# Graph network on one core: attention maxima by scans, 808 chunks, bf16 parts and DVE-weighted sums

## The chip, the cores and the metric

The kernel runs on one core of one Trainium2 chip. The metric is device microseconds of one launch, as the median over several runs; a profiled execution gives the trace and has its own time and span. The engines are PE (matrix products), DVE (vector), ACT (scalar functions and copies), POOL (here gathers, scatters and some vector work) and SP (which issues the plain DMAs).

## The reference

Four graph layers run one after the other on x of shape (3125, 256) and 100,000 directed edges sorted by destination; each layer's result is added to x and layer-normalised. The third layer, attention with H = 8 heads of 32, is the one that the change rewrites:

```python
h = (x @ W.T).reshape(n, H, D)
h_src, h_dst = h[src], h[dst]
alpha = einsum('ehd,hd->eh', h_src, a_src) + einsum('ehd,hd->eh', h_dst, a_dst)
enc = relu(edge_attr @ edge_W.T + edge_b).reshape(-1, H, D)
alpha = alpha + sum(enc * h_dst, axis=-1)
alpha = where(alpha >= 0, alpha, 0.2 * alpha)
amax = segment_max(alpha, dst, n)
ex = exp(alpha - amax[dst])
attn = ex / maximum(segment_sum(ex, dst, n)[dst], 1e-10)
out = segment_sum(h_src * attn[..., None], dst, n) + bias
```

The first layer is two graph convolutions (gather x[src] times a norm, sum by dst, product with weights, relu), the second a tensor-product layer summed by src, the fourth a normalised sum by src.

## The kernel before, in words

The program is a chain of stages with a barrier of all engines (`meet`) between them. Nodes lie in NB = 25 blocks of 128. The first stage ranks the edges and scatters a record of each (source index, destination lane, weight, three attributes) into a table in DRAM, in which edges stand by destination. The table is cut into chunks of 128 edges, one per partition, and a chunk holds edges of one unit only. For the destination side a unit is a quarter block of 32 nodes (`SUB`, `NBD` = 100 units), which with the padding of each unit makes NCD = 880 chunks. Four stages loop over these chunks: the first pass and the second pass of layer 1, and the logits stage and the sums stage of the attention. The third and the fourth layer loop over 832 other chunks (NCS, by source).

In each such loop POOL gathers the 128 source rows of a chunk with an indirect DMA into a ring of slots (24 in the first pass, 12 in the second and in the logits stage), PE multiplies them by one-hot matrices, and DVE adds the product to the block's sums. A gather waits until its slot is free, so POOL runs ahead by as many chunks as there are slots. Each engine executes its own instructions in order; semaphores tie them, and SP's DMAs wait in SP's order.

The attention has a preparation (the product of x with W, per-head products with a_src and a_dst on DVE, the table written to DRAM) and then two loops.

- Logits stage: per chunk PE turns the lanes' one-hots (made by ACT), looks up the destination's row (`L1590`) and encodes the edge's attributes (`L1585`), ACT keeps the relu, DVE multiplies the two (`L1621`), adds the source's logit (`L1623`) and reduces by head (`L1628`). SP stores the gathered row in `rows_spill`. For the maxima, each group of four chunks is spread over 8 heads x 32 nodes with -BIG where the node is another one, by DVE and POOL half each (`masked_part`, `L1501`), PE transposes it (`L1604`), DVE takes the maximum over the edges (`L1656`) and merges it into the unit's running maxima in `small` (`L1664`).
- Sums stage: per chunk PE looks up the maxima by another transposed one-hot (`L1563`, `L1758`), DVE subtracts and clamps, ACT takes the exponential, SP brings the stored rows back, DVE weights the rows of even chunks and POOL those of odd ones (`L1712`), PE sums by the one-hot (`L1769`) and DVE adds to the block (`L1801`).

The order of an engine's work within a loop is written out by offsets, as in DVE's logits loop, where the maximum trails the product by eight chunks:

```python
for n in range(NCD + 21):
    c = n - 9      # product and add
    c = n - 10     # reduction by head
    c = n - 11     # masks, leaky maximum, masked halves
    c = n - 17     # maxima over the edges
    c = n - 21     # merge into the unit's maxima
```

## Time and profile before

| | us |
|---|---|
| median of 3 runs (lowest, highest) | 10139.46 (10114.37, 10154.46) |
| the profiled execution: time, span | 10145.34, 10143.3 |
| busy over the span: PE, DVE, POOL, ACT | 7396.5, 6831.3, 6648.2, 3628.1 |
| mean granted TensorE clock, share of full speed | 0.796 |

A busy time is the time in which an engine executes instructions; a share over the whole span is a mean over stages with different limits, so stages are read one by one. Times in the trace are microseconds from the start of the span; a line number is that of the kernel before.

### The profile page before, as it was taken

To read this page: it belongs to the slowest core of one execution; us is meant where nothing else is said; L and a number is where in the kernel's file an instruction comes from. 1 tells how busy PE (TensorE), PEld (TensorE's weight loads), DVE (VectorE), ACT (ScalarE), POOL (GpSimd) and SP (SyncE) were. 2 spreads that over 40 slices of the span, in tenths; PEclk is the share of its full clock that TensorE was granted. 3 is DMA by queue.
4 is the path that set the end of the run, shared out by engine and by line. 5 is a ranking of instruction groups with operands and counts; after the bars stand their busy time and mean duration, and the time that the engine had idled before them with its cause. 6 is when DMAs were issued, how large, how long until landed. Compare 5 with 4: busy or idle time off the path is not lost. (4 is left out here: it accounts for less than half of the span.)

```text
span 10143.3 us, 138240 instructions
## 1 busy us (share of the span) xinstructions
PE 7396.5 (73%) x31552; PEld 4730.9 (47%) x31552; DVE 6831.3 (67%) x22268; ACT 3628.1 (36%) x10969; POOL 6648.2 (66%) x7181
## 2 busy tenths in 40 slices
PE   4888878824555578877777778477777789968886
PEld 3777754413443333334311115355555578843332
DVE  9999940006777655555699994699999977763334
ACT  1112247721222200000578874355555567710000
POOL 2777777776777667773588882277777744437775
PEclk9777779966777765666799997799999999975555
DMA  3222235524333533334455553244444555523334
GB/s 112 86 82 94 102 105 171 167 71 124 101 101 101 89 102 105 105 105 80 129 169 173 173 172 62 76 143 143 142 143 142 140 142 157 155 82 105 105 105 89
DMA packets 803572, 1204.93 MB, mean 119 GB/s; under 512 B 156923, under 2 KB 647139, under 8 KB 789853
## 3 DMA queue, kind: packets, MB, share of 16 engines
q0 software_dynamic: 256768, 581.35, 23.2%
q1 hardware_dynamic: 546013, 614.73, 18.7%
q8 instruction: 288, 4.72, 0.2%
q14 instruction: 503, 4.12, 0.1%
HBM read 930.46 MB, written 265.07 MB: 118 GB/s over the span
## 5 line engine op out<-in xcount | busy, mean ns | idle before, releaser
L1004 PE MATMUL bank<-big,ring 128*128 128x256 f32 x1760 | 647.4, 545 | 781.7 <-issue 540.3
L1294 PE MATMUL bank<-ring,wts 128*128 128x512 f32 x1664 | 937.7, 648 | 372.0 <-DVE acc L1281 197.2
L1510 POOL DMA_INDIRECT ring<-att_table,rec_d_sb x880 | 837.3, 951 | 545.3 <-DVEq L189 305.2
L925 POOL DMA_INDIRECT big<-x_table,rec_d_sb x880 | 909.3, 1033 | 322.7 <-issue 188.0
L308 POOL DMA_INDIRECT rec_s<-acc,big x784 | 815.4, 1040 | 441.1 <-issue 257.7
L1216 POOL DMA_INDIRECT ring<-y_table,idx_s x832 | 813.9, 978 | 413.8 <-DVEq L189 203.0
L1069 PE MATMUL bank<-ring 128*128 128x256 f32 x1760 | 914.3, 637 | 224.7 <-DMA ring<-h_table,rec_d_sb 175.2
L1042 POOL DMA_INDIRECT ring<-h_table,rec_d_sb x880 | 833.4, 947 | 345.3 <-issue 185.9
L1042 POOL DMA_INDIRECT ring<-scaled_table,idx_s x832 | 787.5, 947 | 354.5 <-issue 198.0
L1876 PE MATMUL bank<-ring 128*128 128x256 f32 x1664 | 879.6, 642 | 190.5 <-DMA ring<-scaled_table,idx_s 85.7
L308 POOL DMA_INDIRECT rec_d<-x_res,big x784 | 763.5, 974 | 260.0 <-issue 260.0
L1004 PEld LDWEIGHTS bank<-big,ring 128*128 128x128 f32 x1760 | 483.1, 285 | 945.8 <-issue 847.5
L1237 ACT ACTIVATE ring<-ring,big 128x64 f32<-128x64 f32 x2496 | 680.3, 335 | 253.4 <-DVE ring L1259 226.5
L1069 PEld LDWEIGHTS bank<-ring 128*128 128x128 f32 x1760 | 412.0, 284 | 726.6 <-DMA ring<-h_table,rec_d_sb 698.5
L1294 PEld LDWEIGHTS bank<-ring,wts 128*128 128x128 f32 x1664 | 253.4, 191 | 1055.7 <-POOL ring L1208 479.2
L1061 DVE TENSOR_TENSOR acc<-acc,bank 128x256 f32 x880 | 370.2, 421 | 529.5 <-PE bank L1069 486.6
L1876 PEld LDWEIGHTS bank<-ring 128*128 128x128 f32 x1664 | 395.6, 289 | 674.2 <-DVE ring L1858 361.1
L1590 PE MATMUL bank<-big,ring 128*128 x1760 | 580.9, 413 | 69.4 <-DVE ring L1623 64.6
L1712 POOL TENSOR_TENSOR ring<-acc,ring 128x256 f32<-128x256 f32 x440 | 314.1, 733 | 450.5 <-ACT ring L1739 450.5
L1559 ACT ACTIVATE ring<-bank 128x256 f32<-128x256 f32 x880 | 338.9, 385 | 655.6 <-PE bank L1585 546.4
L447 PE MATMUL bank<-big,wts 128*128 128x25 f32 x3136 | 476.8, 311 | 124.6 <-issue 121.6
L1585 PE MATMUL bank<-acc,ring 128*128 128x256 f32 x1760 | 561.2, 402 | 0.0
(271 smaller groups left out, 17532.5 us busy)
## 6 DMA issues: line engine op xcount, KB each, us to landing
rows_spill<-ring SPq DMA_DIRECT2D x880, 128.0 KB, 1.9
acc<-rows_spill SPq DMA_DIRECT2D x880, 128.0 KB, 2.2
weights_dram<-acc SPq DMA_DIRECT2D x104, 1024.0 KB
ring<-weights_dram SPq DMA_DIRECT2D x832, 128.0 KB, 2.3
ring<-key_dram SPq DMA_DIRECT2D x98, 1024.0 KB
big<-x_table,rec_d_sb POOLq DMA_INDIRECT x880, 2.8
ring<-h_table,rec_d_sb POOLq DMA_INDIRECT x880, 2.8
ring<-att_table,rec_d_sb POOLq DMA_INDIRECT x880, 3.0
```

What stands on the lines that cost most here:

```text
L308: g.indirect_dma_start(out=table, out_offset=bass.IndirectOffsetOnAxis(ap=row_of[k][:, j:j + 1], axis=0), in_=stage[:, j, :], in_offset=No ...
L925: g.indirect_dma_start(out=xg[:, c % RG, :], out_offset=None, in_=x_table, in_offset=bass.IndirectOffsetOnAxis(ap=recd3i[:, c, D_IDX:D_IDX ...
L1004: pe.matmul(ps[c % 8][:, 0:D], onehot[:, c % 8, :], xg[:, c % RG, 0:D], start=True, stop=True).then_inc(summed.s, 1)
L1042: g.indirect_dma_start(out=slot[:, c % ring_len, :], out_offset=None, in_=table, in_offset=bass.IndirectOffsetOnAxis(ap=index(c), axis=0)) ...
L1069: pe.matmul(ps[c % 8][:, 0:D], hot4[:, c % 4, :], hg[:, c % R2, :], start=True, stop=True).then_inc(summed.s, 1)
L1216: g.indirect_dma_start(out=yg[:, n % RY, MUL:], out_offset=None, in_=y_table, in_offset=bass.IndirectOffsetOnAxis(ap=idx_s[:, n:n + 1], ax ...
L1237: ins = a.mul(dots[:, c % 2, d * MUL:(d + 1) * MUL], y[:, (1 + d) * MUL:(2 + d) * MUL], recs3[:, c, S_SH + 1 + d:S_SH + 2 + d])
L1294: pe.matmul(ps[6 + u % 2], oh1[c // 4 % 2][:, c % 4, :], mid[:, c % 2, 0:512], start=(c % GS == 0), stop=(c % GS == GS - 1)).then_inc(summ ...
L1510: g.indirect_dma_start(out=ag[:, n % R3, :], out_offset=None, in_=att_table, in_offset=bass.IndirectOffsetOnAxis(ap=recd3i[:, n, D_IDX:D_I ...
L1585: pe.matmul(ps[4 + c % 2][:, 0:D], rec_t2[:, (c // 16) % 2, :], wexp[:, c % 16, :], start=True, stop=True).then_inc(enc_done.s, 1)
L1590: pe.matmul(ps[1 + c % 3][:, 0:TW], oh2_t[:, c % 8, :], big[:, bass.ds(blk.at(c) * TW + h_at, TW)], start=True, stop=True).then_inc(heads_ ...
L1876: pe.matmul(ps[4 + u % 4][:, 0:D], oh4[:, c % 4, :], sg[:, c % R4, :], start=(c % GS == 0), stop=(c % GS == GS - 1)).then_inc(summed.s, 1)
```

## The change

It does four things.

1. Units on the destination side are whole blocks of 128 nodes instead of quarters, so NCD is 808. The record's field for the lane within a quarter becomes the destination's number as a float.
2. In the first pass PE turns four fields of all records (three attributes and the lane), DVE cuts the attributes into three bf16 parts each, and SP stores them edge by edge in DRAM (`ea_dram`, `dl_dram`). The logits stage loads them back for 16 chunks at a time.
3. The maxima: in the logits stage PE multiplies a one-hot that DVE makes from the broadcast lanes by the destination's row in three bf16 parts, and encodes the edges with bf16 parts in one product. After 16 chunks PE transposes their logits (a row is one head of one chunk), and DVE runs a forward and a backward maximum scan along the edges, with an added -BIG wherever the destination changes. What a destination gets from other chunks is carried ahead of the sums stage by two scans over the chunks and 16 adds and maxima per half of the chunks.
4. In the sums stage the maxima are subtracted at once for half of the chunks each, nothing is looked up, DVE weights the rows of every chunk, and POOL only clears the sums.

The preparation of the attention folds a_src and a_dst into the weights, so that one product of width 272 gives rows and logits, and DVE cuts the destination's rows into three parts. The diff, cut to its core:

```diff
-NCD = up((E + (P - 1) * -(-N // SUB)) // P, 16)
+NCD = up((E + (P - 1) * NB) // P, 8)
-            field(stage_d[:, :, D_DL32], dst_i, 0, SUB - 1)
+            v.tensor_copy(stage_d[:, :, D_DST], dst_i)
...
+        def rows_tensor():
+            pe.wait_ge(rec_in.s, 16)
+            for f, where in enumerate(row_fields):
+                for g_i in range(NT):
+                    c0 = last_chunk(g_i)
+                    ins = pe.transpose(ps[2 * f + g_i // 4][:, g_i % 4 * P:(g_i % 4 + 1) * P],
+                                       recd3[:, c0:c0 + P, where], ident)
+                ins.then_inc(rows_turned.s, 1)
+        def rows_vector_parts():
+            for f in range(4):
+                v.wait_ge(rows_turned.s, f + 1)
+                if f >= 2:
+                    v.wait_ge(rows_out[f % 2].s, 16 * 6)
+                for lo, hi, bank in halves:
+                    ins = v.tensor_copy(part[:, 0, lo:hi], bank[:, 0:hi - lo])
+                then_v(ins)
+                if f < 3:
+                    for lo, hi, bank in halves:
+                        ins = v.tensor_tensor(row_left[:, lo:hi], bank[:, 0:hi - lo], part[:, 0, lo:hi], ALU.subtract)
+                    then_v(ins)
+                    then_v(v.tensor_copy(part[:, 1, :], row_left))
+                    then_v(v.tensor_tensor(row_left, row_left, part[:, 1, :], ALU.subtract))
+                    then_v(v.tensor_copy(part[:, 2, :], row_left))
+                v.drain().then_inc(rows_split.s, 1)
...
         def first_vector():
             then_v(v.memset(acc0, 0.0))
+            v.wait_ge(rec_in.s, 16)
+            rows_vector_parts()
         def first_tensor():
+            rows_tensor()
+            pe.wait_ge(rows_split.s, 4)
...
         def logits_sync():
-            for c in range(NCD):
-                sp.wait_ge(gathered.s(c, R3), gathered.n(c, R3))
-                sp.dma_start(rows_spill[c], ag[:, c % R3, 0:D]).then_inc(spill.s(c, R3), 16)
+            for n in range(-16, NCD):
+                if n % 16 == 0:
+                    i = n // 16 + 1
+                    if i < NBT:
+                        if i >= 3:
+                            sp.wait_ge(heads_done.s, heads_done.n(16 * (i - 2)))
+                        sp.dma_start(hot_n[:, i % 3, 0:nc_i * P], dl_dram[16 * i:16 * i + nc_i] ... .to_broadcast([P, nc_i * P]))
+                        if i >= 2:
+                            sp.wait_ge(enc_done.s, enc_done.n(16 * (i - 1)))
+                        for j in range(3):
+                            sp.dma_start(ea_t[i % 2][j * 32:j * 32 + 9, 0:nc_i * P], ea_dram[:, 16 * i:16 * i + nc_i] ...)
+                if n >= 0:
+                    sp.wait_ge(gathered.s(n, R3), gathered.n(n, R3))
+                    sp.dma_start(rows_spill[n], ag[:, n % R3, H:TW]).then_inc(spill.s(n, R3), 16)
         def logits_pool():
-                    for k in (1, 3):
-                        masked_part(g, 4 * i + k).then_inc(masked_g.s, 1)
         def logits_tensor():
+                    if c >= 3:
+                        pe.wait_ge(added_logits.s, added_logits.n(c - 2))
+                    for s in range(3):
+                        ins = pe.matmul(ps[c % 3][:, 0:TW], hot_n[:, i % 3, k * P:(k + 1) * P],
+                                        big_b[:, bass.ds(at + s * TW, TW)], start=(s == 0), stop=(s == 2))
+                    pe.matmul(ps[3 + c % 2][:, 0:D], ea_t[i % 2][0:96, k * P:(k + 1) * P], wexp[0:96, :],
+                              start=True, stop=True).then_inc(enc_done.s, 1)
+                    # after each 16 chunks: transposes of logits, turns and maxima
         def logits_vector():
+            def columns(i):
+                v.wait_ge(hot_in.s(i, 3), hot_in.n(i, 3))
+                v.tensor_scalar(rows_i, rows_i, lane, None, ALU.is_equal).then_inc(hots_made.s, 1)
+            for n in range(NCD + 16):
+                    if c % 16 == 8 and c // 16 + 1 < NBT:
+                        columns(c // 16 + 1)
+                    v.tensor_tensor(prod2[:, c % 2, :], hd[:, 0:D], enc[:, c % 3, :], ALU.mult)
+                    v.tensor_tensor(alpha[:, c, :], hd[:, D:TW], ag[:, c % R3, 0:H], ALU.add)
+                    v.tensor_reduce(reds[:, (c - 1) % 32, :], prod2[:, (c - 1) % 2, :] ..., AX.X, ALU.add)
+                    if n == end + 2:
+                        then_v(v.tensor_tensor(here, here, reds[:, r0:r0 + parts // H, :], ALU.add))
+                        v.scalar_tensor_tensor(out=here, in0=here, scalar=0.2, in1=here, op0=ALU.mult, op1=ALU.max)
+                    if n == end + 8:
+                        v.tensor_tensor_scan(forth[0:parts, :], turns[0:parts, i % 2, 0:P], ps[5][0:parts, 0:P], -BIG,
+                                             ALU.add, ALU.max)
+                        v.tensor_tensor_scan(both[0:parts, i % 2, ::-1], turns[0:parts, i % 2, P:0:-1],
+                                             forth[0:parts, ::-1], -BIG, ALU.add, ALU.max)
...
         def sums_pool():
-            for c in range(1, NCD, 2):
-                weighted_rows(g, c).then_inc(msgs_g.s, 1)
+            g.memset(hsrc, 0.0).then_inc(accs_zeroed.s, 1)
+        def carry_vector():
+            v.tensor_tensor_scan(reach_f, turn_f, fwd, -BIG, ALU.add, ALU.max)
+            then_v(v.tensor_tensor_scan(reach_b[:, ::-1], turn_b[:, ::-1], bwd[:, ::-1], -BIG, ALU.add, ALU.max))
+            for half in range(2):
+                for h in range(H):
+                    for away in (off_first, off_last):
+                        v.wait_ge(carry_spread.s, carry_spread.n(k + 1))
+                        v.tensor_tensor(part[:, k % 2, :], ps[k % 8][:, 0:CH], away[:, cs], ALU.add)
+                        ins = v.tensor_tensor(amax[:, cs, h], amax[:, cs, h], part[:, k % 2, :], ALU.max)
+                        then_v(ins)
+                v.tensor_tensor(alpha[:, cs, :], alpha[:, cs, :], amax[:, cs, :], ALU.subtract).then_inc(lowered.s, 1)
         def sums_vector():
+            for n in range(NCD + 4):
+                    weighted_rows(v, c).then_inc(msgs_v.s, 1)
+                c = n - 4
+                    v.tensor_tensor(here, here, ps[c % 8][:, 0:TW], ALU.add).then_inc(added.s, 1)
```

## Rows read from the trace of the kernel before

**Rows 1.** Five stages: length; busy PE, PEld, DVE, ACT, POOL; clock, DMA share, GB/s.

```profile
2338.00:3546.00 1208.00, 647.38 (x1760) 483.08 (x1760) 882.51 (x2415) 293.09 (x991) 909.26 (x880) 0.73 0.42 99
3587.00:4714.00 1127.00, 914.32 (x1760) 412.04 (x1760) 601.47 (x1757) 0.00 (x0) 832.99 (x880) 0.61 0.41 103
6400.00:6499.00 99.00, 44.77 (x155) 31.70 (x155) 43.93 (x104) 23.70 (x76) 0.00 (x0) 0.67 0.11 35
6499.00:8171.00 1672.00, 1248.05 (x6215) 972.02 (x6214) 1522.02 (x5280) 852.40 (x2255) 1187.05 (x1320) 0.94 0.52 141
8171.00:8934.00 763.00, 714.07 (x4400) 626.65 (x4400) 583.57 (x1777) 553.60 (x1541) 314.07 (x440) 0.99 0.52 153
```

**Rows 2.** POOL's gathers by line: duration ns min/median/max, first and last start.

```profile
L925 POOL DMA_INDIRECT big<-x_table,rec_d_sb x880: 942/947/1997, 2338.3 to 3514.4; - x176
L1042 POOL DMA_INDIRECT ring<-h_table,rec_d_sb x880: 942/947/1013, 3586.6 to 4693.1; - x176
```

**Rows 3.** POOL's waits in the second pass: us in total, times, longest us.

```profile
POOL ring L1042 <- issue: 185.9, 610, 0.3
```

**Rows 4.** Groups of instructions, whole run, shapes apart: count, busy us, mean ns, idle before.

```profile
L1801 DVE TENSOR_TENSOR acc<-acc,bank 128x264 f32 x880 | 373.8, 425 | 107.2 <-PE bank L1769 64.6 <-DVE acc L1801 38.0 <-issue 1.2
L1656 DVE TENSOR_REDUCE ring<-bank 128x4 f32<-128x512 f32 x440 | 281.1, 680 | 0.2 <-PE bank L1604 0.2
L1712 DVE TENSOR_TENSOR ring<-acc,ring 128x256 f32<-128x256 f32 x440 | 188.7, 429 | 62.4 <-ACT ring L1739 62.0
L429 PE MATMUL bank<-big 128*128 128x250 bf16 x98 | 29.9, 305 | 0.0
```

**Rows 5.** Timeline, start of the first pass: start us, us, engine, line.

```profile
2332.79 1.22 DVE L946 TENSOR_TENSOR ring<-iota,rec_d_sb 128x1024 f32<-128x1024 f32 x1
...
2350.06 0.17 DVE L964 TENSOR_TENSOR small<-big,small 128x8 f32<-128x8 f32 x1 [8.87 <-DMA big<-x_table,rec_d_sb]
...
2356.65 1.22 DVE L946 TENSOR_TENSOR ring<-iota,rec_d_sb 128x1024 f32<-128x1024 f32 x1
2357.12 1.56 POOL L925 DMA_INDIRECT big<-x_table,rec_d_sb  x1 [0.30 <-issue]
```

**Rows 6.** DMA issues: count, KB each, median us to landing.

```profile
key_dram<-ring SPq DMA_DIRECT2D x2, 384.0 KB, 7.1
```

**Rows 7.** Timeline of DVE, preparation of the attention, two blocks in a row.

```profile
6422.45 0.42 DVE L1448 TENSOR_REDUCE acc<-ring 128x8 f32<-128x256 f32 x1
6422.91 0.42 DVE L1447 TENSOR_TENSOR ring<-big,wts 128x256 f32<-128x256 f32 x1
...
6425.08 0.42 DVE L1448 TENSOR_REDUCE acc<-ring 128x8 f32<-128x256 f32 x1
```

**Rows 8.** Timeline of DVE in the logits stage, one chunk.

```profile
6962.57 0.42 DVE L1621 TENSOR_TENSOR ring<-bank,ring 128x256 f32<-128x256 f32 x1
6962.91 0.16 DVE L1623 TENSOR_TENSOR ring<-bank,ring 128x8 f32<-128x8 f32 x1
6962.98 0.41 DVE L1628 TENSOR_REDUCE ring<-ring 128x8 f32<-128x256 f32 x1
6963.31 0.15 DVE L1664 TENSOR_TENSOR small<-small,ring 128x2 f32 x1
```

**Rows 9.** Two DVE lines: duration ns min/median/max, first and last start, shapes.

```profile
L504 DVE TENSOR_TENSOR_SCAN ring<-small,ring x2: 211/289/367, 159.3 to 835.0; 128x25 f32<-128x25 f32 x1, 128x100 f32<-128x100 f32 x1
L1053 DVE TENSOR_SCALAR ring<-iota,rec_d_sb,norm x880: 337/341/584, 3581.8 to 4709.5; 128x128 f32<-128x128 f32 x176
```

**Rows 10.** Timeline of DVE in the sums stage.

```profile
8605.85 0.42 DVE L1712 TENSOR_TENSOR ring<-acc,ring 128x256 f32<-128x256 f32 x1
...
8606.54 0.17 DVE L1787 TENSOR_TENSOR ring<-big,bank 128x32 f32<-128x32 f32 x1
```

**Rows 11.** Timeline of PE in the sums stage: first product, and one 6 us later.

```profile
8184.13 1.25 PE L1769 MATMUL bank<-ring,acc 128*128 128x264 f32 x2 [1.17 <-DVE ring L1712]
...
8190.13 0.69 PE L1769 MATMUL bank<-ring,acc 128*128 128x264 f32 x2
```

More of the change, by code:

```diff
@@ L1406, in attention_sync @@
             load(bias, everywhere("L2_gnn_bias", D))
-            with nc.allow_non_contiguous_dma("the transposed edge weights, once"):
+            with nc.allow_non_contiguous_dma("the transposed edge weights and the heads' vectors, once"):
                 sp.dma_start(ew_dram[0:3, :], t["L2_gnn_edge_W"].rearrange("n f -> f n")).then_inc(ew_out.s, 16)
+                for k, name in enumerate(("L2_gnn_a_src", "L2_gnn_a_dst")):
+                    load(acol[:, 2 * k:2 * k + 2], t[name].rearrange("h d -> (h d)").rearrange("(k p) -> p k", p=P))
@@ L1409, in attention_sync @@
             sp.dma_start(ew_dram[3:4, :], t["L2_gnn_edge_b"].rearrange("(o n) -> o n", o=1)).then_inc(ew_out.s, 16)
             sp.wait_ge(ew_out.s, 32)
[L1411 to L1416 removed]
+            sp.wait_ge(rows_out[0].s, 16 * 12)
+            sp.wait_ge(rows_out[1].s, 16 * 8)
+            sp.wait_ge(wexp_zeroed.s, wexp_zeroed.n(1))
@@ new lines, in program @@
+        E1 = ring.shape[1] - 8 * P
+        assert o <= E1
+        ea_t = [edges.bitcast(BF16) for edges in (wts[:, 0:8 * P], ring[:, E1:E1 + 8 * P])]
+        enc = cut(wts, 1536, 3 * D, 3, D)
+        RB = 16
+        spill = slots("spill", RB)
+        hot_in, ea_in = slots("hot_in", 3), slots("ea_in", 2)
+        hots_made, heads_done, enc_done = again(mixed, NCS), again(dotted, NCS), again(reduced, NCS)
+        made_heads, added_logits, reduced_heads = again(scaled_y, NCS), again(mids_v, NUS), again(mids_g, NUS)
@@ new lines, in sums_tensor @@
+            pe.wait_ge(carry_used.s, carry_used.n(4 * H))
+            pe.wait_ge(accs_zeroed.s, accs_zeroed.n(1))
+            for c in range(NCD):
+                pe.wait_ge(hot_made.s, hot_made.n(c // 4 + 1))
+                pe.wait_ge(msgs_v.s, msgs_v.n(c + 1))
+                if c >= 8:
+                    pe.wait_ge(added.s, added.n(c - 7))
+                pe.matmul(ps[c % 8][:, 0:TW], oh3[c // 4 % OH3][:, c % 4, :], msg[:, c % 8, :],
+                          start=True, stop=True).then_inc(summed.s, 1)
```

749 lines of the change are left out of this document (386 added, 363 removed).

## The prediction

> **What bounds the kernel now.** I read the busy time by stage first, because barriers between the stages let each be judged alone. The reader is to see five windows [rows 1]: the first pass (1208 us), the second (1127), the attention's preparation (99), its logits stage (1672) and its sums stage (763). The third pass, the fourth and the records' scatters keep their instruction counts under the diff, so they stand outside the sum.
>
> Next I read the gathers one line at a time. In the second pass 880 of them start between 3586.6 and 4693.1 us, 1.259 us apart, though one lasts 947 ns [rows 2]; the rest is a fixed pause of about 0.3 us, which the waits book as "issue", never longer than 0.3 us [rows 3]. So about 1.26 us per chunk is what POOL needs for a gather, and no stage with one gather per chunk can go below it. The second pass runs at that floor. The first pass runs at 1.338 us per chunk ((3514.4 - 2338.3) / 879), because some gathers last up to 1997 ns [rows 2].
>
> The logits stage is far above the floor: 1672 / 880 = 1.90 us per chunk. There DVE is busy 1522 of 1672 us, against 1248 for PE and 852 for ACT [rows 1]. DVE is the bound. The maxima alone cost it 440 reductions of 680 ns, 281 us [rows 4], and the masks and the merges into `small` come on top. The sums stage has PE busy 714 of 763 us [rows 1]; PE bounds it, since each chunk needs transposed one-hots and a lookup of the maxima beside the weighted sum.
>
> **The change part by part.**
>
> *808 chunks instead of 880* act in four stages. Second pass: 72 x 1.259 = -91 us. First pass: 72 x 1.338 = -96 us.
>
> *The exact parts in the first pass.* After its clear of the sums DVE now cuts the turned record rows into bf16 parts before it starts on the first chunk. Per field that is five steps over 896 columns; the nearest row is the 1024-column comparison at 1.22 us [rows 5], so 5 x 1.1 = 5.5 us, and three fields and a copy make about 18 us. The third field waits for the stores of the first. These move 256-byte pieces; the nearest row is a store of 384 KB in 768 pieces of 512 bytes, 7.1 us [rows 6], so a wait between 0 and 20 us. DVE starts 18 to 38 us late. Its cover: the gathers start at 2338.3 us [rows 2] and DVE idled 8.87 us for the first eight [rows 5], and POOL may run 24 gathers (24 x 1.26 = 30 us, to 2369) ahead of the sums. From a start at 2332.79 [rows 5] moved by 18 to 38 us, the first sum (2353 before) comes between 2359 and 2380, so POOL stalls 0 to 11 us. Afterwards DVE catches up, having been busy only 882.5 of 1208 us [rows 1]. I take +10, bounds 0 and 30. Were there no cover, it would be the whole 38.
>
> *Preparation of the attention.* Before, a block takes DVE 2.63 us (6422.45 to 6425.08), two products and two sums with their waits [rows 7]. Now it takes five dependent steps on 264 columns; a dependent step of 256 columns follows its predecessor in 0.46 us at most, so up to 2.3 us, with 25 blocks at least 8 us less, 10 as I take it. The folded weights, 16 small copies and the three-part edge weights add 5 us ahead of the first block. I take -5, bounds -13 and +15.
>
> *Logits stage.* Gone from POOL are the masked halves, from DVE the masks, the 440 reductions and the merges, from PE the transposes of one-hots. What stays on DVE per chunk is product, add and reduction: from 6962.57 to 6963.31 us these take 0.74 us from start to start [rows 8]. New, once per 16 chunks, are a comparison over 2048 bf16 columns, an add and a leaky maximum over 128 columns and two scans over 128. A scan costs 211 ns for 25 columns and 367 for 100 [rows 9], 2.08 ns per column, so 0.43 us each. The comparison lies between 0.35 us (the scalar comparison of the second pass, 341 ns [rows 9]) and 2.4 us (twice the 1.22 us of 1024 columns [rows 5]). In all 1.8 to 3.8 us per 16, or 0.11 to 0.24 per chunk; DVE needs 0.85 to 0.98 us, and even with every busy time uncompressed about 1.2. ACT loses its one-hots. PE now makes four bf16 products; a bf16 product of 250 columns lasts 305 ns [rows 4], so at most 4 x 0.32 = 1.29 us, and less where they overlap. The sixteen DMA engines had a share of 0.52 [rows 1], 0.52 x 1672 / 880 = 0.99 us per chunk; the broadcast tiles add 32 KB per chunk, by the price of the sums stage (0.52 x 763 / 880 = 0.45 us for 128 KB) 0.11. That is 1.10, under the floor too. So the bound moves from DVE to POOL's gather: 808 x 1.259 = 1017 us. Around it: DVE prepares the turns and flags for about 16 us before its first chunk while POOL can issue only 12 gathers (15 us), so +5; the last landing and last batch of scans, +11; gathers delayed by two-input DVE steps, +12 (51 batches at 0.25, half the step of a scan). The stage takes 1045 us, so 1045 - 1672 = -627. Bounds: 1023 (floor and ends only) and 1100 (PE at 1.29, plus ends and delays).
>
> One wait is added on SP: every 16 chunks it waits for PE's products before it loads the next tiles, the spills are queued behind, and POOL refills a slot only after its spill. PE is at most three chunks ahead of DVE's adds, and an add follows its gather, so this wait is over before the next spill could start: 0 us, with 12 slots (15 us) as cover.
>
> *Which DVE steps delay a gather.* In the first pass a gather of 2357.12 us lasts 1.56 us while a DVE comparison of two SBUF operands runs from 2356.65 [rows 5]; in the second pass DVE makes a comparison with scalars for each chunk and no gather lasts over 1013 ns [rows 2, 9]. The Trainium skill says, in "SBUF — State Buffer", section "Who interferes with whom", that a scalar comparison in a two-port mode holds the port which the gather's descriptors need until it ends, and that a two-operand step should not hurt descriptor generation. By that rule 51 long comparisons would each hold up a gather; by the rows they would not, and I follow the rows.
>
> *Sums stage.* DVE takes over POOL's half of the weighting. From start to start a weighting and an add take 0.69 us together (8605.85 to 8606.54 [rows 10]); with single busy times, 425 + 429 ns [rows 4], they take 0.85. I take 0.76, nearer to the timeline, for a block number's register work: 808 x 0.76 = 614 us. PE keeps one f32 product per chunk, 0.69 us at full clock and 1.25 us before the clock rose [rows 11], so it has just room. POOL's clear of the sums lies beside the carry. New ahead of it is the carry: two scans of 808 columns (2.08 ns each column, 1.8 us each) and edges, 6 us; 32 steps of an add and a maximum over 404 columns, dependent (between 0.46 us [rows 7], the step of 256 columns, and 0.46 x 404 / 256 = 0.73; 0.62 each as I take it) x 2 x 32 = 40 us; two subtractions of 3232 columns, 7 us; 53 in all, with PE's first products at the low clock 58. With 12 us for the ends, 614 + 58 + 12 = 684 against 763: -79. Bounds: 0.69 per chunk and 50 us give 610 (-153), 0.85 plus register loads and 70 us give 800 (+37).
>
> The sum: -91 - 96 + 10 - 5 - 627 - 79 = -888, and -2 for the few steps taken out ahead of the first scatter (an estimate, between 0 and -4), -890. From the profiled span of 10143.3 us this gives 9253, and 2 us lie around the span. The profiled execution is 6 us above the median of the three runs, so I forecast 9250.
>
> **The rivals.**
>
> *Logits paced by DVE after all.* DVE executes in order and waits for PE, ACT, POOL in each chunk; before, it idled 150 of 1672 us [rows 1], and batches of scans now sit between. At 1.5 us per chunk the stage is 1212 + 30 us, +197, the total 9450. Against it: 0.85 to 0.98 us of work leave a quarter of the pace free, and three banks of heads let PE run ahead.
>
> *Sums no faster.* DVE alone now carries what DVE and POOL shared. At 0.85 us per chunk and a carry of 70 us the stage is 800 us, the total 9365; if PE stayed at the low clock (1.25 us per chunk) 1070 us, the total 9640. Against it: the clock stood at 0.99 over the old stage [rows 1].
>
> *The long comparisons hold the gathers.* If each of the 51 costs a gather between 0.35 and 2.4 us, the logits stage gains 18 to 122 us and the total is about 9320. The Trainium skill's "SBUF — State Buffer", section "Who interferes with whom", is the rule that would bring this about.
>
> *Slower than before.* The tiles for 16 chunks go through SP's queue behind each chunk's spill. If a load took so long that DVE stood 18 us in each of 51 batches, 51 x 18 = 918 us would eat the gain; a load is issued about 8 chunks (10 us) ahead, so this decides from a landing time of 28 us. 384 KB landed in 7.1 us [rows 6], and these are 512 KB.
>
> **How the numbers follow.** The forecast gets 0.63, its own range being 9170 to 9340; the held gathers 0.10; DVE-paced logits 0.12; sums no faster 0.12; slower 0.02; no difference 0.01. The range from 9165 to 9450 holds the first two, most of the milder sums and half of the DVE-paced cases. A measurement of this kernel can tell about 0.5%, 51 us. Faster by more: 0.97, within: 0.01, slower: 0.02.
>
> **What would show it.** Right: the gathers of the logits stage start about 1.26 us apart with POOL waiting only for issue, DVE clearly below 90% there, the stage near 1045 us; the sums stage near 684 us with about 55 us before its first weighting and DVE its busiest engine; second pass near 1036 us. Wrong: POOL waiting for DVE's adds in the logits stage, gathers there with a mean well over 950 ns, PE at the low clock in the sums stage, or a first pass over 1130 us.

## The result and the profile after

The changed kernel takes 9210.5 us in the median of 9 runs (9168 to 9225), the kernel before, on the same chip, 10129.2 us in the median of 10: ratio 0.909, with a 95% interval from 0.907 to 0.911. The forecast was 9250 us. The profiled execution took 9220.6 us, its span is 9218.8 us. The five stages of [rows 1] now read as follows; the columns are the same.

```profile
2346.00:3449.00 1103.00, 591.69 (x1617) 443.42 (x1618) 821.78 (x2236) 269.05 (x910) 836.91 (x808) 0.73 0.39 102
3490.00:4514.00 1024.00, 880.49 (x1616) 384.19 (x1616) 549.02 (x1613) 0.00 (x0) 765.41 (x808) 0.58 0.38 104
6170.00:6278.00 108.00, 44.07 (x170) 29.90 (x170) 65.53 (x216) 18.55 (x55) 0.02 (x1) 0.74 0.12 36
6278.00:7326.00 1048.00, 729.68 (x3538) 395.23 (x3538) 782.92 (x2705) 359.58 (x1162) 780.31 (x808) 0.68 0.84 237
7326.00:8011.00 685.00, 592.33 (x1682) 262.50 (x1680) 623.09 (x1690) 411.27 (x1216) 5.60 (x1) 0.94 0.54 156
```

In the logits stage DVE has gone from 1522 us in 1672 to 783 us in 1048. Who sets the pace there is read from the gathers and from what POOL waits for. The gathers of the three stages, one row each (duration in ns, first and last start), answer to [rows 2]:

```profile
L951 POOL DMA_INDIRECT big<-x_table,rec_d_sb x808: 942/947/1984, 2346.2 to 3428.1; - x162
L1071 POOL DMA_INDIRECT ring<-h_table,rec_d_sb x808: 942/947/1012, 3490.6 to 4500.9; - x162
L1652 POOL DMA_INDIRECT ring<-att_table,rec_d_sb x808: 942/947/2125, 6278.0 to 7308.4; - x162
```

They start 1.341, 1.252 and 1.277 us apart. POOL's waits in the logits stage (us in total, times, longest) answer to [rows 3]:

```profile
POOL ring L1652 <- issue: 173.1, 568, 0.3
POOL ring L1652 <- DVE acc L1764: 76.8, 238, 4.5
POOL ring L1652 <- DMA rows_spill<-ring: 1.2, 1, 1.2
```

The 238 waits put down to DVE last 0.32 us on average, about as long as the fixed pause of 0.3 us after every gather; only a few at the start are longer. POOL runs near its floor here: 1.277 us per gather, where the second pass has 1.252. DVE's groups in the same stage (count, busy us, mean ns, idle before) are the new steps beside [rows 8] and [rows 9]:

```profile
L1761 DVE TENSOR_TENSOR ring<-bank,wts 128x256 f32<-128x256 f32 x808 | 341.8, 423 | 126.9 <-ACT wts L1713 36.1 <-PE bank L1671 2.5 <-DVE ring L1771 1.0
L1771 DVE TENSOR_REDUCE ring<-ring 128x8 f32<-128x256 f32 x808 | 329.5, 408 | 0.0
L1764 DVE TENSOR_TENSOR acc<-bank,ring 128x8 f32<-128x8 f32 x808 | 126.4, 156 | 132.3 <-DMA ring<-att_table,rec_d_sb 131.2
L1746 DVE TENSOR_SCALAR big<-big,lane 128x2048 bf16<-128x2048 bf16 x50 | 37.1, 743 | 0.0
L1794 DVE TENSOR_TENSOR_SCAN ring<-ring 128x128 f32<-128x128 f32 x50 | 21.3, 426 | 1.7
```

The maxima, 281 us of reductions before [rows 4], now cost DVE two scans per 16 chunks in this stage, some 42 us in all, and the carry ahead of the sums, 74 us.

To see where the 924.5 us between the two spans went, I cut both at the first gather of each stage (and at the carry's first scan, 7326.5 us):

| stretch, each up to the next one's start | before | after | difference | forecast |
|---|---|---|---|---|
| up to the first pass | 2338.3 | 2346.2 | +7.9 | -2 |
| first pass and its product | 1248.3 | 1144.4 | -103.9 | -86 |
| second pass and its product | 1310.5 | 1208.5 | -102.0 | -91 |
| third pass to the attention's first gather | 1601.9 | 1578.9 | -23.0 | -5 |
| logits | 1672.0 | 1048.5 | -623.5 | -627 |
| sums and the layer's end | 859.7 | 779.6 | -80.1 | -79 |
| fourth pass to the end | 1112.6 | 1112.7 | +0.1 | 0 |

### The profile page after: what moved, and what is told of

The parts are those of the page before. It is cut to its first block and busy times, and to the rows that moved or that the text cites. A ratio compares the mean times of both kernels' runs of the same rounds, so it can differ in the third digit from the quotient of the medians.

```text
span 9218.8 us, 113673 instructions
## 1 busy us (share of the span) xinstructions
PE 6663.1 (72%) x25911; PEld 3719.0 (40%) x25911; DVE 6020.5 (65%) x19329; ACT 2963.0 (32%) x9449; POOL 5800.7 (63%) x6086
## 5 line engine op out<-in xcount | busy, mean ns | idle before, releaser
L1652 POOL DMA_INDIRECT ring<-att_table,rec_d_sb x808 | 780.3, 966 | 533.5 <-DVEq L188 282.4
L307 POOL DMA_INDIRECT rec_s<-acc,big x784 | 826.9, 1055 | 439.0 <-issue 256.1
L951 POOL DMA_INDIRECT big<-x_table,rec_d_sb x808 | 836.9, 1036 | 302.1 <-issue 168.5
L1997 PE MATMUL bank<-ring 128*128 128x256 f32 x1664 | 879.5, 643 | 190.7 <-DMA ring<-scaled_table,idx_s 102.9
L1098 PE MATMUL bank<-ring 128*128 128x256 f32 x1616 | 880.5, 659 | 154.4 <-DMA ring<-h_table,rec_d_sb 113.2
L1033 PE MATMUL bank<-big,ring 128*128 128x256 f32 x1616 | 591.6, 544 | 533.0 <-issue 483.4
L1071 POOL DMA_INDIRECT ring<-h_table,rec_d_sb x808 | 765.4, 947 | 307.5 <-issue 197.7
L1671 PE MATMUL bank<-big 128*128 x2424 | 597.6, 372 | 281.0 <-DVE acc L1764 239.9
L1033 PEld LDWEIGHTS bank<-big,ring 128*128 128x128 f32 x1616 | 443.3, 285 | 681.1 <-issue 592.0
L1882 PE MATMUL bank<-ring 128*128 128x264 f32 x1616 | 545.9, 425 | 78.8 <-issue 58.6
L1713 ACT ACTIVATE wts<-bank 128x256 f32<-128x256 f32 x808 | 310.4, 384 | 694.0 <-PE bank L1676 667.4
L441 PEld LDWEIGHTS bank<-big,wts 128*128 128x128 f32 x3136 | 462.9, 238 | 134.5 <-issue 127.0
```

Source lines behind the costliest of these rows:

```text
L307: g.indirect_dma_start(out=table, out_offset=bass.IndirectOffsetOnAxis(ap=row_of[k][:, j:j + 1], axis=0), in_=stage[:, j, :], in_offset=No ...
L441: ins = pe.matmul(ps[4][:, q * NB:(q + 1) * NB], lane_hot[half][:, q - half * HT, :], snap[at_b % 2][:, q, :], start=True, stop=True)
L951: g.indirect_dma_start(out=xg[:, c % RG, :], out_offset=None, in_=x_table, in_offset=bass.IndirectOffsetOnAxis(ap=recd3i[:, c, D_IDX:D_IDX ...
L1033: pe.matmul(ps[c % 8][:, 0:D], onehot[:, c % 8, :], xg[:, c % RG, 0:D], start=True, stop=True).then_inc(summed.s, 1)
L1071: g.indirect_dma_start(out=slot[:, c % ring_len, :], out_offset=None, in_=table, in_offset=bass.IndirectOffsetOnAxis(ap=index(c), axis=0)) ...
L1098: pe.matmul(ps[c % 8][:, 0:D], hot4[:, c % 4, :], hg[:, c % R2, :], start=True, stop=True).then_inc(summed.s, 1)
```

## The experiments

Every ratio is to the kernel before, run on the same chip beside it. A stretch is read from one profile each.

**What sets the pace of the logits stage.**

```diff
-                                    prod2[:, c % 2, :].rearrange("p (h d) -> p h d", h=H), AX.X,
+                                    prod2[:, c % 2, :].rearrange("p (h d) -> p h d", h=H)[:, :, 0:4], AX.X,
```

> Logits stage alone is edited: the reduction by head reads 4 of the 32 products of each head, so seven eighths of that sum are left out. It takes about 0.17 instead of 0.41 us. Theory A, POOL's gather sets the pace: DVE's busy time falls by some 190 us and the stage stays between 1040 and 1048 us. Theory B, DVE's chain sets it: the stage falls by up to 808 x 0.24 = 190 us, towards 860.

9201 us, ratio 0.907 (0.903 to 0.911). The reduction fell from 408 to 176 ns and DVE's busy time by 164 us. The stage, from its first gather to the carry's first scan, takes 1045.4 us instead of 1048.5; six of the kernels below, which don't edit it, take 1044.0 to 1049.1, so nothing came of the 164 us. DVE's busy time is the third figure behind the length (the window is as wide as above, but for 1 us):

```profile
6279.00:7326.00 1047.00, 692.07 (x3538) 399.22 (x3538) 619.28 (x2706) 362.03 (x1170) 780.05 (x809) 0.71 0.84 237
```

Theory A holds: DVE no longer sets the pace, and the gathers' spacing (1.274 us here) is POOL's, as the prediction says.

**What stretches gathers in the logits stage.**

```diff
-                    if c % 16 == 8 and c // 16 + 1 < NBT:
-                        columns(c // 16 + 1)
+                    if c % 16 >= 8 and c // 16 + 1 < NBT:
+                        short_columns(c // 16 + 1, c % 16 - 8)   # 256 of the 2048 columns
```

> Logits stage alone is edited: each comparison of 2048 bf16 columns with a scalar (743 ns) becomes eight of 256 columns, one per chunk. Theory A, a long comparison with a scalar holds a gather that meets it: 47 of the 51 long ones met a gather that lasted over 960 ns, 11 us together; in short pieces most of that goes, the gather mean falls from 966 to about 952 ns and the stage from 1048 to about 1036 us. Theory B, those gathers are late because the tiles of the next 16 chunks are loading: nothing changes, 1048 us. If DVE paced the stage, seven more instructions per batch would add up to 51 x 0.4 = 20 us.

9205 us, ratio 0.909 (0.906 to 0.912), so the total tells nothing at this size. The stage does: the mean gather is 953 ns, and first to last gather take 1021.1 us instead of 1030.5 (1026.4 to 1032.6 in the changed kernel and seven others that don't edit the stage). Theory A holds; a long comparison with a scalar does hold a gather. The gathers over 960 ns beside a comparison lose 1.5 us together, where they lost 11. Of those left, the longest lie beside the preparation of the tables at the stage's start, in which DVE makes steps of 808 columns with two SBUF operands.

```profile
L1652 POOL DMA_INDIRECT ring<-att_table,rec_d_sb x808: 942/946/2127, 6258.3 to 7279.4; - x162
```

**What stretches gathers in the first pass.** Two kernels; the first makes eight short comparisons, the second keeps the long one and takes one SBUF operand from it:

```diff
-                    v.tensor_tensor(dst_hot[i % 3], rows(iota, 8, P), lanes(recd3[:, 8 * i:8 * i + 8, D_DL], 8, P), ALU.is_equal)
+                    for k in range(8):
+                        ins = v.tensor_scalar(dst_hot[i % 3][:, k, :], iota, recd3[:, 8 * i + k, D_DL:D_DL + 1], None, ALU.is_equal)
```

> First pass alone is edited: DVE's comparison of 1024 columns with two SBUF operands, once per 8 chunks, becomes eight comparisons of 128 columns with a scalar. Theory A, the long comparison of two SBUF operands holds POOL's gathers: in the changed kernel 101 of the 159 first-pass gathers over 960 ns lie beside such a comparison, 69 us together, and the mean is 1037 ns against 948 in the second pass, where each chunk has one comparison with a scalar. So the mean falls to about 950 ns, the gathers start 1.26 us apart instead of 1.34, and the pass from the first gather to the last add falls from 1102 to about 1035 us, although DVE is busy some 100 us longer (8 x 0.3 for 1.22 us per 8 chunks). Theory B, the first pass is paced elsewhere (the landing of the wider rows, DVE's own chain): 1102 us or more. Theory C, the comparisons with a scalar are what holds gathers: the mean stays at 1037 ns or rises. By the Trainium skill's SBUF - State Buffer, Who interferes with whom, theory C would be expected of 128 fp32 columns with a scalar in a two-port mode, and the two-operand comparison should not delay descriptor generation.

```diff
+            iota_bank = ps[0][:, 3 * P:4 * P]
+            then_v(v.tensor_copy(iota_bank, iota))
...
-                    v.tensor_tensor(dst_hot[i % 3], rows(iota, 8, P), lanes(...), ALU.is_equal)
+                    v.tensor_tensor(dst_hot[i % 3], rows(iota_bank, 8, P), lanes(...), ALU.is_equal)
```

> First pass alone is edited: the same comparison of 1024 columns, in one instruction, reads the lane numbers from PSUM, so that one SBUF operand is left. Theory A (the second SBUF operand is what holds the gathers): the comparison still lasts about 1.2 us, yet the gather mean falls from 1037 to about 950 ns and the pass from 1102 to about 1035 us. Theory D (any instruction of that length holds them): the mean stays near 1037 ns and the pass near 1102 us. Theory B (the pass is paced elsewhere): the mean falls and the pass stays.

fp_scalars: 9117 us, ratio 0.900 (0.897 to 0.903), mean gather 960 ns, first to last gather 1020.4 us instead of 1081.9. fp_psum: 9146 us, ratio 0.904 (0.901 to 0.906), mean gather 951 ns, 1013.2 us. The groups of POOL's gathers (count, busy us, mean ns, idle before) and the comparison's own row (duration in ns) in fp_psum:

```profile
L951 POOL DMA_INDIRECT big<-x_table,rec_d_sb x808 | 768.2, 951 | 301.1 <-issue 169.5 <-PE bank L1035 76.5 <-DMA x_table<-big 55.1
L975 DVE TENSOR_TENSOR ring<-bank,rec_d_sb x101: 1216/1218/1225, 2359.0 to 3350.8; 128x1024 f32<-128x1024 f32 x101
```

and the same gathers in the changed kernel, with the comparison:

```profile
L951 POOL DMA_INDIRECT big<-x_table,rec_d_sb x808 | 836.9, 1036 | 302.1 <-issue 168.5 <-PE bank L1033 77.4 <-DMA x_table<-big 56.2
L973 DVE TENSOR_TENSOR ring<-iota,rec_d_sb x101: 1216/1217/1253, 2356.8 to 3417.0; 128x1024 f32<-128x1024 f32 x101
```

The comparison lasts 1.22 us in both. With one operand in PSUM no gather notices it; with both in SBUF it costs 69 us. Theory A holds, and D (any long step) is out; a reduction of the same 1.22 us was beside the gathers in both. The short scalar comparisons are not free either: in fp_scalars 81 gathers beside one last longer, 7 us together, 0.33 us at most. The profiled executions gained more than the pass itself, 114 and 123 us, mostly because the third layer's output, which isn't edited, ran at a higher granted clock. The rows hold that output and the attention's preparation behind it; first the changed kernel, then fp_psum:

```profile
5990.00:6278.00 288.00, 177.14 (x778) 149.53 (x778) 129.51 (x412) 65.99 (x217) 1.04 (x3) 0.62 0.05 14
```

```profile
5918.00:6153.00 235.00, 128.67 (x778) 106.62 (x778) 128.66 (x409) 64.64 (x212) 1.02 (x2) 0.76 0.06 17
```

That is 53 us for the same work of TensorE, between its level of 1.2 GHz, which the clock of 0.50 in part of that stretch is, and that of 2.4. Nearly all of it lies in the output alone: 199 us at a clock of 0.56 in the changed kernel, 150 at 0.77 in fp_psum and 170 at 0.67 in fp_scalars. Why the clock rose earlier in these executions isn't shown. It isn't a gain of the edit that can be counted on: fp_psum's profiled run was its fastest, and its median lies 65 us below the changed kernel's, no more than the 69 us of the pass; that of fp_scalars lies 93 us below.

**What the exact parts cost.** They move ahead of the wait for x:

```diff
             v.memset(x, 0.0).then_inc(x_zeroed.s, 1)
+            v.wait_ge(rec_in.s, 16)
+            rows_vector_parts()
             v.wait_ge(x_in.s, 32)
...
             then_v(v.memset(acc0, 0.0))
-            v.wait_ge(rec_in.s, 16)
-            rows_vector_parts()
```

> The cutting into exact parts (17 us of DVE) moves ahead of the wait for x, where DVE stands idle for 20 us in the changed kernel (2305.5 to 2325.8 us), but PE's transposes are only ready at 2321 us. Theory A, in its place in the changed kernel the cutting costs nothing, because POOL's gathers set the pace from 2346 us on and never wait for a slot: moved, it delays the table that the gathers read, first gather and end of the pass some 8 to 12 us later. Theory B, the cutting costs about 10 us where it stands, as forecast, by a late first sum: moved, the pass ends up to 10 us earlier.

9215 us, ratio 0.908 (0.904 to 0.911). The first gather starts at 2359.4 us and the last at 3442.3, 13 and 14 us later than in the changed kernel and later than in any kernel here that doesn't edit this place (2329 to 2349 us for the first gather), while the pass and its product keep their length (1144.1 us, before this edit 1144.4). Theory A: where the change put them, the parts are hidden behind the first gathers and cost nothing.

**The carry.**

```diff
+            far = (wts[:, 0:NCD], wts[:, 1536:1536 + NCD])
+            for row, away in zip(far, (off_first, off_last)):
+                v.tensor_copy(row, away)
...
-                    for away in (off_first, off_last):
+                    for away in far:
```

> Carry ahead of the sums alone is edited: the two tables of -BIG, whose numbers lie 8 fp32 apart in the records, are first copied into two rows without gaps. In the changed kernel each of the 32 adds takes 872 ns and each of the 32 maxima 882 ns for 404 columns (2.2 ns per column), while the subtraction of 3232 columns without gaps takes 3.53 us (1.09 ns per column). Theory A, the gap of 32 bytes between neighbours halves DVE's speed: the adds fall to about 0.50 us, the maxima, whose operand keeps its gap, stay at 0.88, the two copies cost about 2 us, and the first weighting starts 74 - 32 x 0.37 + 2 = about 64 us after the stage begins. Theory B, the operand in PSUM or PE's products (1.35 us apart) set the price: the adds stay near 0.87 us and the start moves by +2 us. The Trainium skill's SBUF - State Buffer, section on bottlenecks' port table, in its note on cachelines of 16 bytes, says that a step over more than 4 fp32 pays a penalty; that would be theory A.

9207 us, ratio 0.908 (0.906 to 0.910). The add (first the changed kernel's, then this one's) and the maximum that was left alone:

```profile
L1900 DVE TENSOR_TENSOR big<-bank,rec_d_sb x32: 866/872/880, 7335.2 to 7395.1; 128x404 f32<-128x404 f32 x32
```

```profile
L1903 DVE TENSOR_TENSOR big<-bank,wts x32: 570/578/580, 7322.1 to 7373.0; 128x404 f32<-128x404 f32 x32
L1906 DVE TENSOR_TENSOR acc<-acc,big x32: 881/882/894, 7322.7 to 7373.6; 128x404 f32<-128x404 f32 x32
```

The first weighting starts 64.5 us after the first scan instead of 73.9. Theory A holds for the adds: the step of 32 bytes between neighbours is what makes them slow, not PSUM and not PE. But the two copies stand ahead of the first scan, and they read with the same step:

```profile
7306.57 7.03 DVE L1889 COPY wts<-rec_d_sb 128x808 f32<-128x808 f32 x2 [1.28 <-ACTq L188]
```

They take 7.0 us, not the 2 expected, 4.35 ns per column. So the edit is worth 2.4 of its 9.4 us. Why a copy pays more for the step than an add isn't shown. The Trainium skill's "SBUF — State Buffer", in its section "Door 1: The DMA port swizzle (why `[64,N]` ≈ `[32,N]`)", has a note that SBUF is read in lines of 16 bytes and that a step over more than 4 fp32 pays for it; the trace agrees, 2.2 ns per column with the step and 1.4 without.

**Who weights the rows.** POOL takes the odd chunks again:

```diff
             g.memset(hsrc, 0.0).then_inc(accs_zeroed.s, 1)
+            for c in range(1, NCD, 2):
+                weighted_rows(g, c).then_inc(msgs_g.s, 1)
...
-                if c < NCD:
+                if c < NCD and c % 2 == 0:
                     weighted_rows(v, c).then_inc(msgs_v.s, 1)
```

> Undoes one part: POOL weights the rows of odd chunks in the sums stage again, everything else stays as changed. Theory A, DVE is the bound of the stage and its weighting is the price that the change pays: DVE needs 0.34 / 2 + 0.34 + 0.07 = 0.58 us per chunk, PE's products at 0.676 us become the bound, and the stretch from first to last weighting falls from 606 to about 550 to 570 us. Theory B, giving all weighting to DVE was a gain of its own, because a POOL weighting (714 ns in the kernel before) and DVE's steps slow each other at SBUF: the stretch stays at 606 us or grows to 650.

9256 us, ratio 0.912 (0.909 to 0.915): slower than the changed kernel, though the two intervals overlap; the stage is clear. From DVE's first to its last weighting it takes 654.8 us instead of 606.3, and from the carry's first scan to the fourth pass 828.8 us instead of 779.6. DVE has 404 steps fewer and loses by it; the rows of the weighting by engine, and DVE's waits in that stretch:

```profile
L1842 POOL TENSOR_TENSOR ring<-big,ring x404: 612/617/1221, 7365.9 to 8048.7; 128x256 f32<-128x256 f32 x135
L1842 DVE TENSOR_TENSOR ring<-big,ring x404: 416/418/877, 7398.2 to 8053.0; 128x256 f32<-128x256 f32 x135
```

```profile
DVE big L1928 <- DVE big L1928: 87.3, 394, 0.6
DVE big L1928 <- PE bank L1889: 57.8, 62, 2.0
```

Of DVE's 404 weightings 133 now take about twice as long (0.87 us, 60 us more together); each of them starts while a weighting of POOL is running. Of POOL's only 2 last over 0.9 us. And two adds to the same block follow each other with nothing between them, so that the second waits 0.22 us for the first, 394 times. In the changed kernel a weighting fills that gap. Theory B holds, though its reason is only half of it: POOL delays DVE and not the reverse, and the gap between the adds comes on top. PE, which theory A made the next bound, has room here: two products that find their rows ready take 1.13 us together, 0.57 per chunk and not 0.676:

```profile
7702.29 1.13 PE L1889 MATMUL bank<-ring 128*128 128x264 f32 x4 [0.20 <-issue]
```

**The pause at every sixteenth chunk.** In the changed kernel's sums stage DVE's weightings and adds alternate 0.34 us apart, until this (start, us):

```profile
7618.60 0.41 DVE L1837 TENSOR_TENSOR ring<-big,ring 128x256 f32<-128x256 f32 x1
7620.03 0.43 DVE L1921 TENSOR_TENSOR big<-big,bank 128x264 f32 x1 [1.01 <-PE bank L1882]
7620.37 0.42 DVE L1837 TENSOR_TENSOR ring<-big,ring 128x256 f32<-128x256 f32 x1
7620.71 0.42 DVE L1921 TENSOR_TENSOR big<-big,bank 128x264 f32 x1
```

It comes exactly every 16 chunks. The row blames PE. Two kernels load 32 block numbers at a time, and one:

```diff
-            blk = Numbers(v, regs_v, blk_d_row, NB - 1)
+            blk = Numbers(v, regs_v + regs_v2, blk_d_row, NB - 1)    # or regs_v[0:1]
```

> Sums stage alone is edited: DVE loads 32 block numbers into registers per load instead of 16. In the changed kernel the weightings are 0.675 us apart, but 1.78 us at every sixteenth chunk, so a load costs 1.1 us, 51 x 1.1 = 56 us. Theory A, a load has a fixed price: a pause of 1.1 us at every 32nd chunk, and the stretch from the first to the last weighting falls from 606 to about 578 us. Theory B, it is paid per number: pauses of 2.2 us at every 32nd chunk, 606 us. Theory C, the pause comes from PE, which the waits name: it stays at every sixteenth chunk.

9198 us, ratio 0.906 (0.903 to 0.909). The stretch stays at 604.6 us; the pause comes every 32 chunks and is twice as long, and here the row names no other engine:

```profile
7712.78 0.41 DVE L1838 TENSOR_TENSOR ring<-big,ring 128x256 f32<-128x256 f32 x1
...
7715.23 0.43 DVE L1922 TENSOR_TENSOR big<-big,bank 128x264 f32 x1 [2.03 <-issue]
```

> Sums stage alone is edited: DVE loads one block number ahead of each add instead of 16 at every sixteenth chunk. A load of 16 made a pause of 1.10 us (1.78 - 0.675), one of 32 a pause of 2.11 us (2.79 - 0.675), so about 0.063 us per number and 0.09 us per load. Theory A, DVE can fetch a number while an earlier step of it still executes (weightings and adds last 0.42 us and start 0.34 us apart): single loads disappear, and the stretch from the first to the last weighting falls from 606 to about 550 us (808 x 0.675 = 545). Theory B, a load stops DVE whatever runs: 808 x 0.15 = 121 us in place of 56, and the stretch grows to about 670 us.

9389 us, ratio 0.927 (0.923 to 0.930). The stretch grows to 804.4 us (7385.1 to 8189.5), with 0.99 us from one weighting to the next in the median. Theory B of sums_32 and theory B of sums_1 hold, the latter with twice its price: a load stops DVE for about 0.25 us and 0.05 to 0.06 us per number, whatever else runs. PE, which the wait named, was waiting for DVE.

**The number of chunks, and what empty ones cost.**

```diff
-NCD = up((E + (P - 1) * NB) // P, 8)
+NCD = up((E + (P - 1) * NB) // P, 8) + 32
```

> The changed kernel with 32 empty chunks more (840 instead of 808), nothing else. Theory A, each of the four stages is paced by its chunks: first pass 32 x 1.34, second pass 32 x 1.25, logits 32 x 1.28, sums 32 x 0.75, together +148 us, so the smaller number of chunks accounts for 72 / 32 x 148 = 333 us of the change's gain at the changed kernel's paces. Theory B, the attention's stages hang on other work: the gathers' two passes alone, +83 us.

9394 us, ratio 0.928 (0.924 to 0.932): 183 us more, where 148 were expected. From first to last gather or weighting the four stages grew by 43, 46, 64 and 23 us; the logits stage exceeds its pace of 41 by half. Theory A holds, since the attention's stages grow too. But the 32 chunks are all empty, while of the 72 that the change drops 31 were, so the 333 us of theory A are an estimate and not a measured share. Whether empty chunks cost more than others is the next question:

```diff
+            g.iota(pad_d.bitcast(I32).rearrange("p (c r) -> p c r", r=RD)[:, :, D_IDX], [[1, NCD // RD]], base=0,
+                   channel_multiplier=16, ...).then_inc(made.s, 1)
```

> The empty records point at different rows of the tables instead of all at row 0 (source index = 16 x partition + a count). The edges need 793 chunks of the 808, so the last 15 hold empty records only. In the changed kernel DVE's last adds of the logits stage stand 1.9 to 2.0 us apart from 7295 to 7321 us and wait for the gathers' landing, though POOL issues them 1.25 us apart; and 32 empty chunks more (chunks_840) cost the logits stage 64 us where its pace gives 41. Theory A, 128 rows read from one address land slower than 128 different ones: spread, the last adds stand 1.25 us apart, the stage ends 8 to 10 us earlier, the other passes win 0 to 10 us each. Theory B, the landing at the end is slow because of the stores queued on the same DMA engines: nothing changes.

9157 us, ratio 0.904 (0.901 to 0.907). The end of DVE's adds in the logits stage, first the changed kernel, then this one:

```profile
7312.76 0.17 DVE L1764 TENSOR_TENSOR acc<-bank,ring 128x8 f32<-128x8 f32 x1 [0.63 <-DMA ring<-att_table,rec_d_sb]
7314.70 0.17 DVE L1764 TENSOR_TENSOR acc<-bank,ring 128x8 f32<-128x8 f32 x1 [0.89 <-DMA ring<-att_table,rec_d_sb]
7316.51 0.17 DVE L1764 TENSOR_TENSOR acc<-bank,ring 128x8 f32<-128x8 f32 x1 [0.76 <-DMA ring<-att_table,rec_d_sb]
```

```profile
7284.50 0.15 DVE L1766 TENSOR_TENSOR acc<-bank,ring 128x8 f32<-128x8 f32 x1
7285.46 0.15 DVE L1766 TENSOR_TENSOR acc<-bank,ring 128x8 f32<-128x8 f32 x1
7286.58 0.17 DVE L1766 TENSOR_TENSOR acc<-bank,ring 128x8 f32<-128x8 f32 x1
```

The carry's first scan starts 8.8 us after the last gather instead of 18.1. Theory A holds in this stage. The two passes kept their lengths from first to last gather within 2 us, but up to the next stage's first gather the second takes 1201.3 us, where ten executions without this edit took 1205.5 to 1208.5: there too the last chunks are done sooner. This doesn't explain a median 53 us lower. The one profile is 33 us lower: 12 us ahead of the first pass, 6 in it, 7 in the second and 14 in the logits stage, less 6 in the third layer; what the rest is, it doesn't show.

**Four edits together**, fp_psum, lg_short, carry_row and pads_spread:

> Four edits together: lane numbers of the first pass read from PSUM, short comparisons in the logits stage, the carry's tables copied into rows, spread empty records. If the gains add up: 69 + 9 + 9 + 10 = 97 us below the changed kernel, a median near 9113 us, ratio to the kernel before 0.899. The run with the first edit alone measured 9146 us. If the gains of the first pass were partly a higher granted clock in the third layer's output (235 us there instead of 288), the median is near 9100 or near 9150 as that clock falls.

9068 us, ratio 0.897 (0.894 to 0.900), 1.3% below the changed kernel's 0.909, and 45 us below the 9113 expected, whose 9 us for the carry's tables were too many, as seen above. In its profile the first pass and its product are 77 us shorter, the second 9, the logits stage 14 and the sums 10. Of the rest 12 us lie ahead of the first pass and 30 between the third layer's first gather and the attention's, where the granted clock of the output was 0.67 instead of 0.56; neither is edited. Both stages' gathers are near the floor of the second pass (949 and 954 ns on average):

```profile
L953 POOL DMA_INDIRECT big<-x_table,rec_d_sb x808: 942/946/1187, 2333.9 to 3345.4; - x162
L1656 POOL DMA_INDIRECT ring<-att_table,rec_d_sb x808: 940/946/2307, 6149.9 to 7168.9; - x162
```

## Why the prediction came out right, and where its steps missed

The mechanism held: the logits stage went from DVE's pace to POOL's. The single steps missed by more than the total shows: from the first to the sums by +10, -18, -11, -18, +3 and -1 us, together the 34 us between the forecast of -890 and the -924.5 measured in the profiles.

*Up to the first pass: forecast -2, measured +7.9.* The mean scatter of source records was 1040 ns before and 1055 in the changed kernel, but it is 1032 to 1057 ns over the runs above, which share this code: 784 x 0.025 = 20 us between executions. The term is below what one profile can tell.

*Second pass: -91, measured -102.* The last 14 gathers before stood 1.46 to 1.88 us apart, those of the changed kernel 1.25. The edges need 834 chunks of the 880, and 793 of the 808: the change drops 31 empty chunks, and empty chunks cost more than the mean of 1.259 us that I charged (chunks_840: 46 us for 32 of them). The gathers account for 96 of the 102 us (1106.5 to 1010.3 from first to last), the work behind the last gather for 6. The end of the stage before, its gathers waiting for PE's sums:

```profile
4689.64 0.95 POOL L1042 DMA_INDIRECT ring<-h_table,rec_d_sb  x1 [0.54 <-PE bank L1069]
4691.44 0.94 POOL L1042 DMA_INDIRECT ring<-h_table,rec_d_sb  x1 [0.85 <-PE bank L1069]
4693.15 0.95 POOL L1042 DMA_INDIRECT ring<-h_table,rec_d_sb  x1 [0.76 <-PE bank L1069]
```

*First pass: -86, measured -104.* The 72 chunks gave 94 us between first and last gather, as forecast (96); the tail after the last gather is 11 us shorter (20 us, before 31). The exact parts, charged with 10 us, cost nothing: the third field waited 0.3 us and the fourth 1.0 us for the stores, where I allowed 0 to 20, and POOL never waited longer than its fixed 0.3 us for a slot, since it may run 24 gathers ahead.

*Preparation: -5, measured -15.5 from its first load to the first gather* (112.0 to 96.5 us), below my bound of -13. Blocks take 2.07 us, within the 2.3 forecast, which gives 14 us; the +5 for the folded weights didn't show. The other 7.5 us of the table's row lie ahead of it, in the third layer, which isn't edited; 7 of them are its output, at a granted clock of 0.56 instead of 0.53.

*Logits: -627, measured -623.5.* The terms: 807 x 1.253 = 1011 (I had 1017), a wait of up to 4.5 us for the first slots (5), 18 us from the last gather to the carry (11; pads_spread shows that 9 of the 18 are the slow landing of empty chunks), stretched gathers 15 us (12). The mean gather of 966 ns is thus a little on the side that I named as a sign of being wrong. The size of the last term is right by luck, as its reason is not. I wrote that the comparisons with a scalar would not hold gathers, since those of the second pass didn't [rows 9], and charged the scans. But those have 128 columns and these 2048: 47 of the 51 hold a gather, by 0.24 us on average, 11 us in all, and lg_short takes 9 of them away; the other 4 us lie at the stage's start. So the rival of the held gathers was at work, far below its range of 18 to 122 us. The Trainium skill's "SBUF — State Buffer", section "Who interferes with whom", expects this of a scalar comparison in a two-port mode, and the trace agrees. Its inference in the same place, that a two-operand comparison leaves descriptor generation alone, the trace contradicts (1036 against 951 ns in fp_psum); another sentence there, that a step with two SBUF inputs contends with what reads SBUF on GpSimd, is the one that fits.

*Sums: -79, measured -80.1, by luck: +16, -8 and -8 us cancel.* The carry took 74 us instead of 58: the term that failed is the step of 404 columns, 0.62 us as I took it from steps without gaps [rows 7], 0.91 us measured from start to start, since in both kinds of step an operand lies 32 bytes apart. The loop took 606 us instead of 614, 0.75 per chunk: 0.675 for the weighting and the add, as in [rows 10], and 0.07 for the register loads, which I had allowed for but not priced. The end took 4 us where I had 12. PE stayed at the high clock (0.94 over the stage). PE had more than "just room": the 0.69 us of [rows 11] is one product by itself, and where two rows lie ready a product takes 0.57 us (sums_half). That DVE sets the pace of 0.675 fits with sums_32 and sums_1, in which a stop of DVE lengthens the loop.

## What to carry to other kernels

When the bound moves to a gather loop, look at what stretches single gathers: compare the mean with the median, and look up what DVE does beside the long ones; an operand moved to PSUM, or a comparison cut in pieces, gives the time back without changing the work. Price a DVE step by rows with the same step between neighbours, not by column count alone, and count the copy that is to remove the step (7.0 us here, for 9.4 saved). Moving work off a slow engine can pay twice when the two engines disturbed each other, so a balance worked out from busy times (0.58 us per chunk for sums_half, 0.81 measured) needs a run.

## What the runs showed of the hardware

- A DVE comparison of 1024 fp32 columns with both operands in SBUF holds gathers up to 1.04 us; beside the same with one operand in PSUM, in the same 1.22 us, no gather lasts over 0.1 us longer.
- In sums_half 151 of DVE's weightings start while POOL weights: 133 of them take over 0.6 us, 0.87 in the median, and the 253 others at most 0.43. POOL's own stay at 0.62 us, but for 2 of 404.
- 808 numbers 32 bytes apart cost a DVE copy 3.5 us, 4.35 ns per column; 404 such numbers cost an add 0.87 us, 2.2 ns per column, and 0.58 us when copied into a row before.
- A load of registers stops DVE: 0.31 us for one number, 1.10 for 16, 2.11 for 32; the wait after it may be put down to an engine that is itself waiting.
- Gathers whose 128 rows are one and the same row land about 1.9 us apart, where gathers of different rows keep up with POOL's 1.25 us.
- The same code of the third layer's output took 150 us at a granted clock of 0.77 and 206 us at 0.54 (fp_psum, carry_row), the largest difference read here that no edit made.
